# A graph-attention layer on one core: normalised output held in PSUM, other mask-term banks, more unit products

### Which function is being tuned?

```python
h = relu(layernorm(x))
Wh = (h @ W).reshape(B, N, 8, 16)
e = s1[:, :, None, :] + s2[:, None, :, :] + edge_emb[adj]     # s1 = Wh.a1, s2 = Wh.a2
e = where(e > 0, e, 0.2 * e)
alpha = softmax(where(adj == 0, -1e9, e), axis=2)
h = einsum('bijh,bjhd->bihd', alpha, Wh).reshape(B, N, 128)
hn = (h - mean(h)) * rsqrt(var(h) + 1e-5) * gamma + beta
out = x + elu(hn)
```

### What was edited?

1. For all batches but the last, `unit_out` on ACT writes the normalised output into `fps` (as `z_ps`) instead of `agg` in SBUF, and gamma, beta, Exp and the upper half of ELU read it there. In the full batches `unit_out` goes from head 4 to head 6, gamma and beta on DVE from head 5 to head 6, Exp from head 6 to the start of head 7 and the upper half of ELU from head 6 to head 7, ahead of the next batch's first `mask_g`. `unit_out` waits for the node values of the next batch to be read; the transposes of the input after next wait for the upper half of ELU.
2. The node values of the next batch are made behind head 4, not head 5.
3. Both tiles of a mask-term quarter lie in one bank of `mps`, and the quarters take the two banks in turn; a quarter waits for the one before the last to be emptied, not for the last.
4. While the first batch is prepared, 13 more products of the unit matrix run on PE, in three places.

```diff
+        z_ps = fps[:, :].rearrange("p (t f) -> p t f", t=T)
+        def mterm_bank(q):
+            return mps[:, q % 2, 0:2 * H * V].rearrange("p (c w) -> p c w", c=2)
...
             def h_transpose(n):
                 pe.wait_ge(ln_done, n + 1)
                 if not is_zero(n):
                     pe.wait_ge(values_done, n * 2)
+                if not (isinstance(n, int) and n < 3):
+                    pe.wait_ge(p_y, n - 2)
+                    settle(pe)
...
             def mterm(b, p, q):
-                if q:
-                    pe.wait_ge(summ_done, b * T + 2 * q)
+                if q > 1:
+                    pe.wait_ge(summ_done, b * T + 2 * (q - 1))
...
-                            last = nc.tensor.matmul(mps[:, c, 0:H * V].rearrange("p (h c) -> p h c", h=H),
+                            last = nc.tensor.matmul(mterm_bank(q)[:, c, :].rearrange("p (h c) -> p h c", h=H),
...
             scores(0)
+            unit_products(6)
             score_rows(0)
+            unit_products(3)
             largest(0)
+            unit_products(4)
...
-                    if front and h == 5:
+                    if front and h == 4:
                         ...
                         node_values(b + 1, 0, T)
...
-            def unit_out(n, t0=0, t1=T):
+            def unit_out(n, dst, t0=0, t1=T, front=False):
                 act.wait_ge(p_shift, n + 1)
                 settle(act)
+                act.wait_ge(values_done, (n + 3) * 2 if front else Bn * 2)
+                settle(act)
                 for t in range(t0, t1):
-                    nc.scalar.activation(agg[:, t, :], agg[:, t, :], ACT.Identity, bias=shift[:, 1, t:t + 1],
+                    nc.scalar.activation(dst[:, t, :], agg[:, t, :], ACT.Identity, bias=shift[:, 1, t:t + 1],
                                          scale=rs[:, 1, t:t + 1]).then_inc(p_unit, 1)
             def out_exp(n):
                 act.wait_ge(p_z, n + 1)
-                nc.scalar.activation(e_out[:, :, :], agg[:, :, :], ACT.Exp, bias=1.0).then_inc(p_exp, 1)
+                nc.scalar.activation(e_out[:, :, :], z_ps, ACT.Exp, bias=1.0).then_inc(p_exp, 1)
...
-                    if post and h == 4:
-                        step = lambda: unit_out(b - 1)
-                        at = 3 if front else 2
+                    if post and h == (6 if front else 4):
+                        step = lambda: unit_out(b - 1, z_ps, front=front)
+                        at = 2
...
-                    if post and h == 6:
+                    if post and h == (7 if front else 6):
                         step = lambda: out_exp(b - 1)
+                        at = 0
...
-                v.tensor_tensor(agg[:, t, :], agg[:, t, :], g_, ALU.mult).then_inc(p_gam, 1)
+                v.tensor_tensor(z[:, t, :], z[:, t, :], g_, ALU.mult).then_inc(p_gam, 1)
                 dve.wait_ge(p_gam, n + 1 + k)
-                v.tensor_tensor(agg[:, t, :], agg[:, t, :], b_, ALU.add).then_inc(p_z, 1)
+                v.tensor_tensor(z[:, t, :], z[:, t, :], b_, ALU.add).then_inc(p_z, 1)
             def elu_upper(n):
-                dve.wait_ge(p_z, n + 1)
+                dve.wait_ge(p_exp, n + 1)
                 dve.wait_ge(x_res_ld, (n + 1) * 16)
-                v.scalar_tensor_tensor(x_res[:, :, :], agg[:, :, :], -1.0, x_res[:, :, :], ALU.max, ALU.add).then_inc(p_y, 1)
+                v.scalar_tensor_tensor(x_res[:, :, :], z_ps, -1.0, x_res[:, :, :], ALU.max, ALU.add).then_inc(p_y, 1)
...
                         sum_parts(b, p, h - 1)
                         split(b + 1, 1 - p, 1)
+                        if post:
+                            elu_upper(b - 1)
                         mask_g(b + 1, 1 - p, 0)
...
                     if h == 5:
-                        if post:
-                            affine(b - 1)
                         if front:
                             values(b + 1, 1 - p)
-                    if h == 6 and post:
+                    if h == (6 if front else 5) and post:
+                        affine(b - 1, z_ps)
+                    if h == 6 and post and not front:
                         elu_upper(b - 1)
```

More of the change, by code:

```diff
@@ L427, in _, with unit_products @@
             pe.wait_ge(consts, CONSTS)
-            for _ in range(WARM):
-                nc.tensor.matmul(acc_flat[1][:, 0:P], ident[:, :], ident[:, :], start=True, stop=True)
+            def unit_products(k):
+                for _ in range(k):
+                    nc.tensor.matmul(acc_flat[1][:, 0:P], ident[:, :], ident[:, :], start=True, stop=True)
+            unit_products(WARM)
             def mask_transpose(n, k):
@@ L512, in mterm @@
             def mterm(b, p, q):
-                if q:
-                    pe.wait_ge(summ_done, b * T + 2 * q)
+                if q > 1:
+                    pe.wait_ge(summ_done, b * T + 2 * (q - 1))
                     if is_first(b) and q == T // 4:
                         pe.wait_ge(mask_done, 2 * K)
-                else:
+                elif not q:
                     pe.wait_ge(mask_done, (b + (1 if is_first(b) or is_last(b) else 2)) * K)
@@ L695, in _ @@
             each_batch(act, batch)
-            unit_out(Bn - 1, 0, R)
+            unit_out(Bn - 1, agg, 0, R)
             for i, k in enumerate(LAST_ORDER):
@@ L738, in find_lone @@
                 dve.wait_ge(mterm_ps, b * (T // 2) + q + 1)
-                v.tensor_scalar(lone[:, 2 * q:2 * q + 2], mps[:, :, DH], 0.0, None, ALU.is_equal).then_inc(lone_done, 1)
+                v.tensor_scalar(lone[:, 2 * q:2 * q + 2], mterm_bank(q)[:, :, DH], 0.0, None, ALU.is_equal).then_inc(lone_done, 1)
             def keep_mterm(b, p, q):
@@ L748, in keep_mterm @@
                     v.scalar_tensor_tensor(summ[p][:, t, :], wsum[p][:, :, :].rearrange("p h c -> p (h c)"), lone[:, t:t + 1],
-                                           mps[:, c, 0:H * V], ALU.mult, ALU.add).then_inc(summ_done, 1)
+                                           mterm_bank(q)[:, c, :], ALU.mult, ALU.add).then_inc(summ_done, 1)
             def ln_in(n, source=x_ln, half=0):
@@ L895, in out_stats, with affine @@
                 v.tensor_scalar(var[:, 1, :], mv[:, 1, :, 1], EPS, None, ALU.add).then_inc(p_var, 1)
-            def affine(n, t=slice(0, T), k=0):
+            def affine(n, z, t=slice(0, T), k=0):
                 if isinstance(n, int) and n == Bn - 1 and t.start:
@@ L1021, in _ @@
             for i, k in enumerate(LAST_ORDER):
-                affine(Bn - 1, slice(k * R, (k + 1) * R), i)
+                affine(Bn - 1, agg, slice(k * R, (k + 1) * R), i)
             out_elu(Bn - 1)
```

### Where does the old version spend its time?

The page is one execution under the profiler, slowest core; times in us unless marked ns, Lnnn a source line. Parts: engine busy times, 40 slices in busy tenths (PEclk is TensorE's granted clock), DMA queues, the critical chain, the costliest instruction groups (busy, mean ns, idle before and its releaser), DMA issues.

```text
span 512.6 us, 15680 instructions
## 1 busy us (share of the span) xinstructions
PE 409.4 (80%) x6560; PEld 398.1 (78%) x6560; DVE 457.8 (89%) x701; ACT 442.6 (86%) x539; POOL 412.3 (80%) x234
## 2 busy tenths in 40 slices
PE   7749899698978699777977879786987998768930
PEld 7639898698877699776976879786987898768930
DVE  4386989998999989999999999999899989996895
ACT  2399899999999899979999899998999999986202
POOL 3199999999997876978689577989999899999401
PEclk9668999988997889978999889989999898888975
DMA  7663769167413743256512863127612062200021
GB/s 135 167 252 31 118 200 196 43 60 238 161 43 61 115 202 124 86 49 168 194 49 84 85 248 125 43 51 91 244 74 85 4 248 83 82 2 3 1 84 41
DMA packets 14898, 55.99 MB, mean 109 GB/s; under 512 B 1648, under 2 KB 2544, under 8 KB 10736
## 3 DMA queue, kind: packets, MB, share of 16 engines
q1 hardware_dynamic: 12656, 46.62, 24.2%
q0 software_dynamic: 2176, 8.39, 16.8%
HBM read 75.71 MB, written 4.46 MB: 156 GB/s over the span
## 4 chain that ended last, share of the span: by engine, by line
DVE 41%; ACT 19%; issue 18%; PE 14%; POOL 5%; DVEq 1%; ACTq 0%; POOLq 0%
ACT g L602 15%; DVE g L729 11%; PE mps L527 8%; DVE sumg L733 7%; POOL g L388 4%; PE acc L506 3%; DVE xp L838 3%; DVE xp L841 2%; DVE stats L882 2%; DVE agg L875 2%; DVE summ L858 2%; PE acc L429 2%; DVE num L857 2%; ACT xn L636 2%; DVE summ L748 1%
## 5 line engine op out<-in xcount | busy, mean ns | idle before, releaser
L388 POOL TENSOR_SCALAR g<-s1bc,bigs 128x1024 uint8<-128x1024 f32 x164 | 350.4, 2136 | 40.7 <-PE acc L506 16.1
L602 ACT ACTIVATE g<-s1bc,bigs 128x1024 fp8e4<-128x1024 f32 x340 | 358.5, 1142 | 0.0
L506 PE MATMUL acc<-xp,g 128*128 128x102 bf16 x4096 | 215.7, 216 | 40.1 <-DVE sumg L733 21.5
L506 PEld LDWEIGHTS acc<-xp,g 128*128 128x128 fp8e4 x4096 | 209.4, 100 | 44.1 <-issue 43.5
L729 DVE TENSOR_TENSOR g<-g,mask 128x2048 uint32<-128x2048 uint32 x64 | 154.5, 2414 | 10.6 <-POOL g L388 7.0
L527 PE MATMUL mps<-xp,mask 128*128 128x136 bf16 x1536 | 127.3, 248 | 29.3 <-DVE summ L748 29.3
L527 PEld LDWEIGHTS mps<-xp,mask 128*128 128x128 fp8e4 x1536 | 122.2, 105 | 31.3 <-issue 31.2
L372 POOL TENSOR_TENSOR rs<-var,minus_half 128x8 f32<-128x8 f32 x16 | 40.0, 2498 | 44.1 <-DVE var L895 32.9
L733 DVE TENSOR_REDUCE sumg<-acc 128x272 f32<-128x816 f32 x64 | 63.8, 997 | 0.2
L644 ACT ACTIVATE agg<-agg,shift,rs 128x128 f32<-128x128 f32 x60 | 23.9, 484 | 24.5 <-POOL shift L376 24.5
L830 DVE TENSOR_TENSOR xp<-fps,xp 128x1024 f32<-128x1024 f32 x16 | 18.8, 1218 | 5.8 <-PE fps L493 5.6
(11 more groups left out here) (72 smaller groups left out, 290.4 us busy)
## 6 DMA issues: line engine op xcount, KB each, us to landing
s1bc<-s_rows SPq DMA_DIRECT2D x32, 1024.0 KB, 6.4
adj<-in_adj_dram POOLq DMA_DIRECT2D x8, 1024.0 KB, 13.9
x_res<-in_x_dram SPq DMA_DIRECT2D x9, 512.0 KB, 3.9
x_ln<-in_x_dram SPq DMA_DIRECT2D x7, 512.0 KB, 5.6
out_dram<-x_res SPq DMA_DIRECT2D x7, 512.0 KB, 2.8
out_dram<-x_res SPq DMA_DIRECT2D x2, 256.0 KB, 2.0
s_rows<-sT SPq DMA_DIRECT2D x8, 32.0 KB, 5.7
w_sb<-in_L_gnn_W_dram SPq DMA_DIRECT2D x1, 64.0 KB, 3.6
```

What stands on the lines that cost most here:

```text
L388: pool.tensor_scalar(gu8[:, h % NG, j, :], s1bc[:, h, :], BIG, bigs2[p][:, j, h:h + 1], ALU.mult, ALU.add).then_inc(gen_pool, 1)
L506: last = nc.tensor.matmul(acc[h % 2][:, t, 0:CP].rearrange("p (a c) -> p a c", a=PARTS), g8[:, h % NG, j, t * P:(t + 1) * P], xp16[p][:, j ...
L602: nc.scalar.activation(g8[:, h % NG, j, :], s1, ACT.Relu, bias=bigs2[p][:, j, h:h + 1], scale=BIG, saturate=False).then_inc(gen_act, 1)
```

### How long did it take before?

| | before |
|---|---|
| median of three runs | 515.38 us (513.54 to 515.83) |
| profiled execution, its time / span | 514.41 us / 512.6 us |
| DVE busy | 457.8 us (89%) |
| ACT busy | 442.6 us (86%) |
| POOL busy | 412.3 us (80%) |
| PE busy | 409.4 us (80%) |
| granted TensorE clock, mean | 0.895 |
| chain that ended last | DVE 41%, ACT 19%, issue 18%, PE 14%, POOL 5% |

### What did the forecast say?

DVE was taken to set the middle batches' pace, ACT close behind. About 10 us gained on DVE (5.5 operations, 5 waits), less 3 for stalls and 1 for unit products, gave 6 us faster: 509 us, 8 in 10 between 503 and 514.5.

### Did it help?

New time over old: 0.9849, so faster.

The changed kernel takes 506.61 us (median of 4 runs, 506.28 to 508.09), the kernel before 514.68 us beside it (4 runs, 513.54 to 515.83). The ratio is 0.9849, with a 95% interval of 0.9816 to 0.9881: about 8 us faster. The profiled execution has a span of 504.5 us, against 512.6.

A forecast was written before the change was run, and what follows sets the result against it.

The forecast's parts named there:

- shorter DVE operations: Output steps on DVE: beta from 1.91 to about 1.2 us, upper ELU 1.33 to about 1.2; some 5.5 us over seven batches.
- DVE's waits: Mask-term quarters and node values: DVE's 16.7 us of waits should lose about a third, 5 us.
- the new order: Exp waiting for beta on ACT, upper ELU ahead of the transposes: stalls and ACT's limit cost 3 us in all.
- the unit products: First batch's preparation: 13 more products cost 4.4 us of PE time, of which about 1 us delays the score rows.
- DVE sets the pace: Middle batches: time off DVE, 0.8 us per batch, helps until ACT is full, about 2 to 3 us per batch.
- The reason given, operands in SBUF or in PSUM: Beta on DVE: 1.91 us with all operands in SBUF, against 1.22 for an equal-sized product with one in PSUM.
- The strongest case for a slower kernel: Exp on ACT waits about 2 us for beta per full batch, ending at about 519 us; slower given 0.14.

### Why was the prediction right, and where its sum was not?

The prediction was 509 us, 503 to 514.5; 506.61 us was measured, 8.1 us under the kernel before. The total and the direction held. Its sum was 5.5 us from shorter DVE operations, 5 us from DVE's waits, less 3 us for the new order and 1 us for the unit products. Measured step by step, the mask term's banks alone gave 6.8 us, the new order of the output's steps (gamma and beta one head later, Exp at the start of a head), with the earlier node values and the unit products but the output still in SBUF, took 10.2 us, and the place in PSUM gave back 11.1 us. The gain from PSUM and the price of the order were both put far too low, and that these two errors offset each other is luck.

**The main cause is the alternate banks of the mask term.** Put alone into the kernel before, they took it from 514.29 to 507.49 us (ratio 0.9875, 0.9837 to 0.9912); taken out of the changed kernel, they brought it back to 513.28 us. So they are worth 6.7 to 6.8 us of the 8. The prediction had the mechanism and gave it, with the earlier node values, 5 us of DVE's waits: PE no longer waits until DVE has emptied the last quarter of the mask term (29.3 us over the kernel before, 1.0 us after, and that for ACT's mask), and DVE no longer waits for quarters (11.1 to 0.4 us). The size was about right; the route was told too narrowly. In the changed kernel DVE's waits as a whole did not fall: its wait for the 0/1 tiles that ACT and POOL make for it rose from 9.7 to 29.2 us. With the banks alone it is ACT's waits that fell, from 9.2 to 3.1 us in four middle batches; the middle batches became 2.1 us shorter each and the last stretch, from the seventh output stage to the end, 1.5 us. The traces show two paths: PE makes the largest score behind a quarter, ACT's exponents hang on it, and ACT's wait for them, 2.5 us, is gone. And ACT's larger wait, for the transposed scores, fell from 6.7 to 3.1 us: DVE, which no longer waits for quarters, delivers its part equally long after its own mark, and ACT comes to it 1.9 us later after that mark in one batch, so that DVE has moved ahead of ACT. Both paths are read off the traces; no run isolates them.

**The step that DVE sets the pace, so that 0.8 us per batch off DVE counts as such, does not stand as it was put.** The durations came out: beta fell from 1.91 to 1.23 us and the upper half of ELU from 1.33 to 1.21 us. The reason given, operands in SBUF or in PSUM, is only half of it for beta, which takes 1.23 us on SBUF operands too when POOL is idle (last section), and does not hold for the upper half of ELU, which took 1.21 us with the output in SBUF as well. What a lighter DVE is worth depends on what goes with it. With the old banks put back the changed kernel, 13.9 us lighter on DVE than the kernel before, took 513.28 us against 514.29 (0.9986, 0.9964 to 1.0009): no gain is shown. In the same new order, PSUM in place of SBUF took 11.4 us off DVE and 11.1 us off the time (8.5 us between the two traced executions). The first comparison carries the price of the order with it, so neither shows what time off DVE alone would do. The choice of engine also rested on a short stretch: in 58 us DVE was busy for 55.67 us and ACT for 54.88, but over 230 us, about four batches, ACT was the busier, 220.82 against 219.18. The Trainium skill, in "Perfetto Trace Analysis", under "Identifying the Most-Contended Engine", takes the engine of highest occupancy as the one to optimise first; here DVE had the highest over the span (89% against ACT's 86%), and time off it that came with the new order, without the banks, did not shorten the kernel. One reason that can be seen: DVE's busy time contains time in which it was held up, such as the 0.8 us by which beta was longer beside POOL.

**The price of the new order was under-sized.** The prediction gave 3 us for ACT's stalls and limit. The full change with the output kept in SBUF, in the new order, took 517.7 us, where the banks alone took 507.5: order, node values one head earlier and unit products without PSUM cost about 10 us. PSUM brought 11 us back. Part of that is read from the traces: on the path unit_out, gamma, beta, Exp that ACT waits for, beta ends sooner, and over four batches ACT waits 1.8 us less for it at Exp and 3.1 us less for the exponents. The shorter beta, 5 us in seven batches, does not account for 11 us; the rest is not explained. So the PSUM part paid mostly for its own order. It left a wait of about 1.4 us per batch at Exp (5.6 us in four batches); with Exp two tiles later that wait was gone and the kernel took 503.87 us (ratio 0.982 against 0.9849, the intervals overlap), and 3.7 us of the wait reappeared as a wait for the exponents. Letting PE's transposes go earlier in the SBUF form changed nothing (517.2 us). How the 10 us divide between the late Exp and the other parts of the order was not measured.

In the last stretch the two parts do not simply add: it lasts 59.6 us before and with the old banks put back, 58.0 with the banks alone and with the output in SBUF, and 56.4 with the full change. Without the banks the rest of the change gains nothing there; with them the place in PSUM gains 1.7 us.

**The unit products, put at 1 us, cost nothing that can be measured.** Without them the kernel took 505.93 us (0.984, 0.98 to 0.9881, against 0.9849 with them). The granted clock from 17 to 60 us was 0.74 in the kernel before and 0.84 in the changed kernel, but 0.85 in the changed kernel without them, so the rise is not shown to be theirs. The first output stage starts between 100.1 and 102.4 us in the traces, early and late with or without them.

**The strongest case for a slower kernel** was that Exp waits for beta on ACT, about 2 us in a batch, with an end near 519 us. The wait exists, at about 1.4 us, and is up to 2.0 us in the middle batches with the output in SBUF, where the kernel does end slower than before, at 517.7 us. The rival named a real cost; the banks and PSUM outweighed it.

### What carries over to other kernels?

When engines share the load evenly, compare their busy times over a whole number of batches: here 58 us put DVE ahead and 230 us put ACT ahead. The batch time less an engine's idle time is only that engine's own work, and its being constant does not show which engine sets the pace; a run that changes what one engine waits for can, and a high busy share can contain time held up by another engine. A PSUM accumulator that one engine fills and another empties can be worth two banks in turn when the filler's next work, not only the product itself, stands behind the emptying; here that was worth 6.8 us of 514. A move that shortens an operation and needs a new order of the work has to be priced as a pair: here one gave 11 us and the other took 10.

### What did the runs show of the hardware?

The same addition of 128x1024 elements (beta) on operands in SBUF took 2.02 us in the middle batches of the kernel before, while POOL worked, and 1.23 us in its last full-size instance, when POOL was idle:

```profile
482.65 1.23 DVE L907 TENSOR_TENSOR agg<-agg,bet 128x1024 f32<-128x1024 f32 x1
```

In a middle batch of the kernel before, gamma and beta on DVE and single 0/1 tiles on POOL lie like this (start us, length us):

```profile
247.49 1.22 DVE L905 TENSOR_TENSOR agg<-agg,gam 128x1024 f32<-128x1024 f32 x1
247.72 1.96 POOL L388 TENSOR_SCALAR g<-s1bc,bigs 128x1024 uint8<-128x1024 f32 x1
248.74 2.02 DVE L907 TENSOR_TENSOR agg<-agg,bet 128x1024 f32<-128x1024 f32 x1
249.78 1.97 POOL L388 TENSOR_SCALAR g<-s1bc,bigs 128x1024 uint8<-128x1024 f32 x1
251.84 1.12 POOL L388 TENSOR_SCALAR g<-s1bc,bigs 128x1024 uint8<-128x1024 f32 x1
```

Gamma starts first and takes 1.22 us. The POOL tile that starts behind it takes 1.96 us, where one that starts after both takes 1.12; beta, which starts while that tile runs, takes 2.02 us, and the tile behind beta 1.97. In each overlapping pair it is the later one that is long.

With one operand in PSUM beta took 1.23 us in all seven instances. The one at 257.13 us ran beside a POOL tile, and that tile too was short:

```profile
257.04 1.12 POOL L392 TENSOR_SCALAR g<-s1bc,bigs 128x1024 uint8<-128x1024 f32 x1
```

Over the whole kernel POOL's 0/1 tiles took 2,020 ns on average in the changed kernel and 2,193 with the output in SBUF. The Trainium skill says in "SBUF — State Buffer", under "Who interferes with whom", that a DVE instruction with two SBUF inputs contends with a GpSimd instruction that reads SBUF, through a port pair that is an exclusive lock, that the order of issue decides which one blocks, and that a DVE instruction with at most one SBUF input, outside the 2-port modes, does not contend. The trace agrees: 2.02 and 1.96 us for the later of two, 1.23 and 1.12 us with one operand in PSUM.
